# Reciprocal square roots of three layer norms: GpSimd's power in place of VectorE's chain

### Which function is being tuned?

```
h = s4d_kernel(x, ...)                       # (16 batches, 128 tokens, 1024)
a = layernorm(h)                             # (h - mean) / sqrt(var + 1e-5), over the 1024
h = h + attention(a, Wq, Wkv, Wo, bo)        # 32 heads of 32, 8 key/value groups, causal softmax
n = layernorm(h)
w = top8(softmax(n @ router.T + bias))       # 64 experts
h = h + n * sum(w) + w @ expert_bias
```

### Which lines change?

Three sets of reciprocal roots move to GpSimd, each as one `tensor_tensor` with the operation `pow` against a tile that holds -0.5. VectorE still adds 1e-5 to the variances, signals GpSimd, and waits for its answer before it uses the result. In GpSimd's order of work the first power stands ahead of all subtractions of w_lo, the second behind the ninth of them, the last two behind everything else.

```diff
+        neg_halves = sb("neg_halves", [P, KVB])
...
+            g.memset(neg_halves[:, :], -0.5).then_inc(exponent_set, 1)
...
             pool.wait_ge(positions_summed, 2 * NCH)
-            for n in range(KD):
+
+            def reciprocal_roots(k, y, var, width):
+                pool.wait_ge(variances_ready, k)
+                g.tensor_tensor(y, var, neg_halves[:, 0:width], ALU.pow).then_inc(rstd_ready, 1)
+
+            reciprocal_roots(1, bvr[:, 1, KVB:NC], bvr[:, 0, KVB:NC], NB)
+            for n in range(KD + 1):
                 weight_low(pool, g, n)
-            for n in range(KD, NW - 2):
+            reciprocal_roots(2, bvr[:, 1, 0:KVB], bvr[:, 0, 0:KVB], KVB)
+            for n in range(KD + 1, NW - 2):
                 weight_low(pool, g, n)
...
             g.memset(eb_one[NE:NE + 1, :], 1.0).then_inc(ones_set, 1)
+            pool.wait_ge(ones_set, 1)
+            for b in range(NB):
+                reciprocal_roots(3 + b, rstd2[:, b:b + 1], cvr[:, b, 0:1], 1)
...
-            def rsqrt(y, var_in, var, i32, tmp):
-                ch.link(ts(var, var_in, EPS, None, ALU.add))
-                ch.link(ts(i32, var.bitcast(I32), 1, None, ALU.logical_shift_right))
-                ch.link(ts(y.bitcast(I32), i32, -1.0, RSQRT_MAGIC, ALU.mult, ALU.add))
-                for _ in range(3):
-                    ch.link(tt(tmp, y, y, ALU.mult))
-                    ch.link(stt(tmp, tmp, -0.5, var, ALU.mult, ALU.mult))
-                    ch.link(stt(y, tmp, 1.5, y, ALU.add, ALU.mult))
...
-                rsqrt(bvr[:, 1, b0:b1], bmv[:, b0:b1, 1], bvr[:, 0, b0:b1], bvr[:, 2, b0:b1].bitcast(I32),
-                      bvr[:, 3, b0:b1])
+                ts(bvr[:, 0, b0:b1], bmv[:, b0:b1, 1], EPS, None, ALU.add).then_inc(variances_ready, 1)
...
             moments(KVB, NC)
+            dve.wait_ge(rstd_ready, 1)
...
             ch.link(ts(bmv[:, 0:KVB, 0], bmv[:, 0:KVB, 0], -1.0, None, ALU.mult))
+            dve.wait_ge(rstd_ready, 2)
...
                 ch.link(v.bn_aggr(cmv[:, b, :], cst[:, b, :]))
+                ts(var, cmv[:, b, 1:2], EPS, None, ALU.add).then_inc(variances_ready, 1)
                 ch.mark(ts(neg_mean[:, b:b + 1], mean, -1.0, None, ALU.mult))
-                ch.link(ts(var, cmv[:, b, 1:2], EPS, None, ALU.add))
-                ch.link(ts(i32.bitcast(I32), var.bitcast(I32), 1, None, ALU.logical_shift_right))
-                ch.mark(ts(y.bitcast(I32), i32.bitcast(I32), -1.0, RSQRT_MAGIC, ALU.mult, ALU.add))
-                ch.link(ts(neg_half, var, -0.5, None, ALU.mult))
-                for _ in range(3):
-                    ch.link(stt(tmp, y, neg_half, y, ALU.mult, ALU.mult))
-                    ch.link(stt(y, tmp, 1.5, y, ALU.add, ALU.mult))
 
             def choose(b):
 
+                dve.wait_ge(rstd_ready, 3 + b)
                 dve.wait_ge(routed, b + 1)
```

More of the change, by code:

```diff
@@ L306, in build @@
         ones_set = sem("ones_set")
+        exponent_set = sem("exponent_set")
+        variances_ready = sem("variances_ready")
+        rstd_ready = sem("rstd_ready")
         N_CONST = 8
@@ L987, in norm_rows @@
             def norm_rows(b):
-                mean, var, neg_half, i32, tmp = cmv[:, b, 0:1], cvr[:, b, 0:1], cvr[:, b, 1:2], cvr[:, b, 2:3], cvr[:, b, 3:4]
-                y = rstd2[:, b:b + 1]
+                mean, var = cmv[:, b, 0:1], cvr[:, b, 0:1]
                 ch.wait()
                 ch.link(v.bn_aggr(cmv[:, b, :], cst[:, b, :]))
+                ts(var, cmv[:, b, 1:2], EPS, None, ALU.add).then_inc(variances_ready, 1)
                 ch.mark(ts(neg_mean[:, b:b + 1], mean, -1.0, None, ALU.mult))
-                ch.link(ts(var, cmv[:, b, 1:2], EPS, None, ALU.add))
-                ch.link(ts(i32.bitcast(I32), var.bitcast(I32), 1, None, ALU.logical_shift_right))
-                ch.mark(ts(y.bitcast(I32), i32.bitcast(I32), -1.0, RSQRT_MAGIC, ALU.mult, ALU.add))
-                ch.link(ts(neg_half, var, -0.5, None, ALU.mult))
-                for _ in range(3):
-                    ch.link(stt(tmp, y, neg_half, y, ALU.mult, ALU.mult))
-                    ch.link(stt(y, tmp, 1.5, y, ALU.add, ALU.mult))
             def choose(b):
+                dve.wait_ge(rstd_ready, 3 + b)
                 dve.wait_ge(routed, b + 1)
```

### What did one profiled run look like?

One profiled execution on the slowest core, in us unless ns is written; L12 is line 12 of the kernel. 1 busy time (PEld: TensorE's weight loads), 2 busy tenths in 40 slices (PEclk: granted clock), 3 DMA queues, 4 the chain that ended last, 5 costly groups with the idle time before them and its releaser, 6 DMA issues.

```text
span 238.8 us, 3476 instructions; the slowest of 8 cores (232.9 to 238.8 us)
## 1 busy us (share of the span) xinstructions
PE 183.0 (77%) x1312; PEld 157.0 (66%) x1312; DVE 165.1 (69%) x315; ACT 91.0 (38%) x155; POOL 117.4 (49%) x106
## 2 busy tenths in 40 slices
PE   0290294069899999890599999279999989999974
PEld 0290294069899999890599999158775355588740
DVE  4799999405556640699846479995865888976882
ACT  4749652874323311461034044024235253112250
POOL 3783997099997720079108348300515841920000
PEclk9999999999999999998579999858999999999985
DMA  5880000000000000018601719919019100000004
GB/s 89 213 312 7 1 3 0 1 1 3 0 0 3 0 3 0 0 38 209 196 0 32 231 74 210 220 37 261 3 25 206 32 3 0 0 3 1 0 1 176
DMA packets 8736, 15.49 MB, mean 65 GB/s; under 512 B 3024, under 2 KB 4304, under 8 KB 8720
## 3 DMA queue, kind: packets, MB, share of 16 engines
q1 hardware_dynamic: 8720, 15.27, 24.6%
HBM read 11.08 MB, written 1.05 MB: 51 GB/s over the span
## 4 chain that ended last, share of the span: by engine, by line
PE 53%; DVE 21%; POOL 12%; issue 6%; DMA 3%; ACT 3%; SPq 1%; DVEq 0%; POOLq 0%; ACTq 0%
PE bank L1084 14%; PE bank L1114 4%; POOL dec L438 4%; DMA wkv<-w_kv 3%; DVE bvr L810 3%; PE bank L1106 3%; PE bank L1261 3%; PE bank L1262 2%; PE bank L1263 2%; DVE bvr L809 2%; PE bank L1181 2%; PE bank L1138 2%; POOL e_im L453 2%; POOL e_re L451 2%; PE bank L1178 2%
## 5 line engine op out<-in xcount | busy, mean ns | idle before, releaser
L360 POOL TENSOR_TENSOR w_lo<-raw,w_hi 128x1024 fp32r<-128x1024 f32 x16 | 37.7, 2372 | 56.3 <-ACT w_hi L598 56.3
L1084 PE MATMUL bank<-g_re,e_re 64*128 64x80 f32 x256 | 41.5, 419 | 22.4 <-ACT x_t L562 11.3
L1084 PEld LDWEIGHTS bank<-g_re,e_re 64*128 64x128 f32 x256 | 35.5, 329 | 23.0 <-issue 22.1
L1084 PE MATMUL bank<-g_im,e_im 64*128 64x80 f32 x256 | 41.3, 417 | 0.0
L1084 PEld LDWEIGHTS bank<-g_im,e_im 64*128 64x128 f32 x256 | 35.7, 330 | 0.0
L790 DVE TENSOR_TENSOR g_re<-bank,k_re 128x480 f32<-128x480 f32 (+1 forms) x11 | 7.0, 638 | 25.1 <-PE bank L1084 25.1
L822 DVE BATCH_NORM_STATS2 bst<-bank 128x6 f32<-128x512 f32 x20 | 13.2, 691 | 12.9 <-PE bank L1106 11.2
L562 ACT ACTIVATE x_t<-bank 128x480 f32<-128x480 f32 (+1 forms) x22 | 11.1, 557 | 26.3 <-PE bank L1084 26.3
L1138 PE MATMUL bank<-xt_hi,w_hi 128*128 128x256 f32 x64 | 19.1, 298 | 0.0
L1139 PE MATMUL bank<-xt_lo,w_hi 128*128 128x256 f32 x64 | 18.4, 287 | 0.0
L1140 PE MATMUL bank<-xt_hi,w_lo 128*128 128x256 f32 x64 | 18.3, 287 | 0.0
(11 more groups left out here) (188 smaller groups left out, 434.8 us busy)
## 6 DMA issues: line engine op xcount, KB each, us to landing
raw<-w_q SPq DMA_DIRECT2D x8, 512.0 KB, 6.5
raw<-w_out SPq DMA_DIRECT2D x8, 512.0 KB, 4.4
q_stack<-q_hi SPq DMA_DIRECT2D x16, 128.0 KB, 3.1
q_stack<-q_lo SPq DMA_DIRECT2D x8, 128.0 KB, 2.4
out<-h SPq DMA_DIRECT2D x4, 256.0 KB, 2.1
c_all<-c_in SPq DMA_DIRECT2D x1, 640.0 KB, 7.0
wkv<-w_kv SPq DMA_DIRECT2D x1, 512.0 KB, 8.3
bo_all<-bo SPq DMA_DIRECT2D x1, 512.0 KB, 5.8
```

The lines of the kernel that those rows point to most:

```text
L360: ops.tensor_tensor(w_lo[:, n % KD, :], raw[n % SLOTS][:, :], w_hi[:, n % KD, :].bitcast(F32), ALU.subtract)\
L1084: ins = mm(bank[u * 2 + h][:, cols], e1[c % E1_BUFS][rows, i, :], gt[u][rows, i, :, :].rearrange("p l c -> p (l c)"), start=first, stop=no ...
```

### How fast was the old version?

| what | value |
|---|---|
| median time of 3 runs | 240.22 us |
| profiled execution: span of its slowest core | 238.8 us |
| TensorE busy | 183.0 us (77%) |
| VectorE busy | 165.1 us (69%) |
| GpSimd busy | 117.4 us (49%), of it 37.7 us in the 16 subtractions of L360, 2372 ns each |
| ScalarE busy | 91.0 us (38%) |
| share of the chain that ended last | PE 53%, DVE 21%, POOL 12%; DVE bvr L810 3%, DVE bvr L809 2% |

### What happened to the run time?

The kernel now needs 6.6% less time.

The changed kernel takes 224.15 us (median) against 240.18 us for the kernel before on the same chip: ratio 0.9344, 95% interval 0.9326 to 0.9362, so 16.0 us less.

The account below looks back on a forecast made before the run. TensorE was taken to set the pace, twice standing still for VectorE. Savings of 9 to 11, 3 to 5 and 1 us at the three norms summed to 13 to 17 off 240.2: 226 us predicted, range 219 to 234.

Parts of the forecast that it names:

- The mechanism: VectorE's chains at the norms: links of 0.17 us take 2.2 to 2.4 us, getting through only between two GpSimd subtractions.
- The first norm: Roots at about 102.5 us instead of a chain ending at 112.1 us; 9 to 11 us less counted.
- TensorE's gap of 9.03 us: TensorE's idle time at the first norm, waiting for VectorE's normalised rows; nearly all of it was to go.
- slow clock: TensorE's slow clock behind the gap at the first norm; perhaps 2 us more to be gained.
- The wide normalisations: Two on VectorE at the first norm; may meet one or two subtractions (2.3 us each), ending by 104 to 108 us.
- The second norm: Chain gives up 7 us; wide copies and products behind it meet subtractions and give back some 3: 3 to 5 us.
- The last norm: Chain of about 1.8 us per batch replaced by a partly hidden trip to GpSimd of 1 us: 1 us in all.
- The price of a power: Time of one power call on GpSimd, estimated at 1 us.
- A power of some 8 us: Strongest way to a slower time: four such calls, kernel ends at 246 us; chance of slower by over 2%: 0.05.

### Why was the prediction right?

The kernel went from 240.18 to 224.15 us; 226 us, within 219 to 234 us, had been forecast.

**The mechanism.** The forecast said that the chain's eleven operations take 0.17 us each by themselves, but some 2.3 us each while GpSimd subtracts weights, since each gets through only between two subtractions. That is the main cause of the gain: the chain's operations no longer stand among the subtractions. It was so for the last four operations of the first norm's chain (2.25 to 2.27 us each, beside subtractions of 2.3 us) and for three of the second's. With the chains left on VectorE and only the subtractions held until a chain's end, every link took 0.16 to 0.17 us and the kernel 228.89 us (240.29 us before, same chip): 11.4 of the 16.0 us came back though no arithmetic had moved. With the arithmetic moved, but the first power behind four subtractions, the roots came at 112.4 us as they had in the kernel before (112.1 us), and the kernel took 236.36 us, 12.2 us more than with the power ahead of them. So where the subtractions stand decides, and hardly how much VectorE computes. The Trainium skill, in "SBUF — State Buffer", section "Who interferes with whom", says that VectorE and GpSimd share one pair of ports as an exclusive lock, held for the whole instruction by whichever issues first. By the same section of the Trainium skill, a VectorE operation contends when it has two inputs in SBUF (with a GpSimd instruction that reads SBUF), or runs in a mode that takes both ports. The traces agree: a subtraction takes 2.3 to 2.4 us, the chain's operations stretched to just that, and VectorE's copy of the queries (q_bf) and its normalisations of [128 x 1024] were held for about one too. The statistics, which read PSUM, stayed at 0.67 to 0.70 us, beside subtractions or not.

**The first norm: forecast 9 to 11 us, measured 12.2 us** (with the power at this norm alone the kernel took 228.12 us against 240.29 us). The forecast was nearly all of TensorE's gap of 9.03 us, and perhaps 2 us of slow clock behind it. The gap closed, as forecast: the statistics by which VectorE frees TensorE's banks come behind the normalisations, and start at 105.53 us instead of 115.54 us. The slow clock was put too low. The granted clock was 1.00 until 112 us, went to 0.50 within the gap and stayed there until 122 us; the changed kernel runs the same lines at 1.00. Eight transposes behind the gap had taken 1.97 us, and take 1.25; the 16 products behind them had taken 3.62 us, and take 1.95. In all the clock cost 2.7 us (6.4 us of work became 3.75 us), and not 2. Another 0.6 us of the 12.3 us between the two sets of transposes lies ahead of the gap: the forecast had no term for it, and its cause is not known. The Trainium skill's "TensorE: Matmul & The Clock Gate", in "Part 1: The HAM clock gate", says that an idle TensorE drops to half its clock; the rows agree, with 1.00 at the start of the gap and 0.50 at its end.

**The wide normalisations: forecast to end by 104 to 108 us, measured 105.6 us.** The first took 0.81 us and the second, behind a subtraction, 2.87 us. The first was free by a margin of 0.37 us: GpSimd's first subtraction started that much behind it, since it waited for the first rounded weight. With the chains kept and the subtractions released by the chain's last operation, both normalisations were held (3.02 and 2.83 us), and TensorE idled 3.17 us.

**The second norm: forecast 3 to 5 us, measured 3.6 us** (228.12 to 224.52 us when this norm went to GpSimd too). The parts came out much as forecast: 8.8 us of chain (143.36 to 152.19 us) became a trip to GpSimd and back of 1.8 us (130.67 to 132.49 us), which is the 7 us forecast. Of these 4.2 us rather than 3 were given back by the copy (0.29 to 2.44 us) and two products (1.29 to 3.30 us) that now meet subtractions. On VectorE's path to the keys 3.1 us are left (14.8 to 11.7 us).

**The last norm: forecast 1 us, measured at most 0.4 us** (224.52 to 224.15 us, not told apart from nothing). This step missed. It took the chain's 1.8 us per batch as lying on the path. But in the kernel before, TensorE's router product for the second batch had ended at 228.25 us and the chain at 228.69 us, so only 0.4 us of the chain lay behind it. In the changed kernel the root is there at 211.96 us, and VectorE waits until 212.92 us for that product. (This chain is also shorter than the eleven operations told of at each norm: behind the add of 1e-5 it has nine, and they are not all in one row of waits.)

**The price of a power, estimated at 1 us a call,** is 0.56 us for one column, 0.71 us for two and 1.65 us for eight. No row of the kernel before had shown one. A power of some 8 us, the way to a slower kernel, did not come about.

**The sum.** 13 to 17 us were forecast and 16.0 us measured; the single figure of 226 us stood for 14.2. That it came so near owes something to two misses of opposite sign: the first norm was worth 1 to 3 us more than forecast, the last some 0.6 us less.

### What carries over to other kernels?

Before counting the operations of a chain on VectorE, compare their durations in the stage with the shortest of the same form. Here small ones that lasted as long as GpSimd's instructions were waiting for them, though the profile counts them as busy; holding GpSimd's work back until the chains were done was by itself worth 11.4 of 16 us. Where a small result is to come from GpSimd, its place in GpSimd's order decides: here the same power, four subtractions later, lost 12 of 16 us. And before holding back an engine, follow what its results free. When the subtractions behind the second norm were held as well, they freed weight slots 5.9 us later, and a queue served in order passed the delay on to the queries' transfers, which had nothing to do with them; nothing was gained.

### What was not expected of the hardware?

- A few tenths of a microsecond in the order of two starts went with 2.2 us: the same normalisation of [128 x 1024] took 0.81 us when it started 0.37 us ahead of the first subtraction, and 3.02 us when the subtraction was released by the same event and is logged 0.10 us behind it. "Whoever issues first gets the shared pair for the whole instruction" is the Trainium skill's rule in "SBUF — State Buffer" under "Who interferes with whom". Who issued first is not to be read off logged starts that lie this close.
- GpSimd's power grows by about 0.16 us a column ((1.65 - 0.71) / 6), against 2.4 us for a subtraction of 1024 columns: cheap for one or two columns, and less so for eight, where the trip of 1.8 us is barely shorter than the undisturbed chain on VectorE (2.3 us in the run with the subtractions held back).
